# Order of the directions, TensorE's subtracts and the ends of two small steps, in a mixing and spatial attention kernel on one core

## The edit

The order of the four directions becomes (1,1), (1,-1), (0,1), (1,0): the vertical direction, the only one that TensorE subtracts, comes last of four in each shift. With it `PE_SUBTRACTS` becomes (2,7), (3,3), (4,3), (5,3), (5,7): TensorE now takes the vertical shift 3 of step 2 and the vertical shift 1 of step 3 in place of the vertical shift 3 of steps 3 and 4. `DVE_SUBTRACTS` keeps its numbers, so that in steps 0 and 1 VectorE has the horizontal plane (330 elements) where it had the diagonal (1,-1) (396), and GpSimd the other way round. The two last moves of differences stand behind copy (4,4), not ahead of it. Steps 0 and 1 end as steps 2 and 3 do: TensorE forms m3 - m1 after piece 5 and after piece 7 of the mixing, ScalarE bends after copy (1,1) and after copy (2,1), and VectorE finishes before x2 of step 1 and before x1 of step 2, with one instruction for each of the two images. The PSUM banks of step 1 are dealt anew to keep bank 1 free. The buffers `u` are allocated in the order of the planes, so their places in SBUF change with it. The edits to the counts of semaphores that follow from this, and the move of `step` ahead of the mixing loop, are left out of the diff where they repeat it.

```diff
-    DIRS = ((1, 1), (1, 0), (1, -1), (0, 1))
+    DIRS = ((1, 1), (1, -1), (0, 1), (1, 0))
-    SMALL_NEXT = (2, 3, 4, 5, 0, 1, 2, 3)
+    SMALL_NEXT = (2, 3, 4, 5, 0, 3, 4, 2)
-    STEP_BANK = {2: 4, 3: 2, 4: 2}
+    STEP_BANK = {0: 1, 1: 2, 2: 4, 3: 2, 4: 2}
-    PE_SUBTRACTS = [(3, 5), (4, 5), (4, 1), (5, 1), (5, 5)]
+    PE_SUBTRACTS = [(2, 7), (3, 3), (4, 3), (5, 3), (5, 7)]
-    DIFFERENCES_AFTER = {(2, 6): [0], (3, 1): [1], (3, 6): [2], (4, 3): [3, 4]}
+    DIFFERENCES_AFTER = {(2, 6): [0], (3, 1): [1], (3, 6): [2], (4, 4): [3, 4]}
-    BEND_AFTER = {(3, 2): (2, 0), (4, 2): (3, 0), (5, 5): (4, 1)}
+    BEND_AFTER = {(1, 1): (0, 0), (2, 1): (1, 0), (3, 2): (2, 0), (4, 2): (3, 0), (5, 5): (4, 1)}
-    FINISH_BEFORE = {3: [("m", 2), ("x", 2)], 4: [("x", 2), ("m", 3)], 5: [("m", 4), ("m", 5)]}
+    FINISH_BEFORE = {1: [("x", 2)], 2: [("x", 1)], 3: [("m", 2), ("x", 2)], 4: [("x", 2), ("m", 3)], 5: [("m", 4), ("m", 5)]}
-    BENT = range(2, T - 1)
+    BENT = range(T - 1)
+    STEP_PARTS = [1, 1, 2, 2, 1]
+    STEP_AFTER_PIECE = {5: 0, 7: 1}
@@ the places of the last step follow the new order
-        m3_last = u[1][:, 0:4].rearrange("p y g x -> p (y g x)")
-        product_last = [m1[(T - 1) % 2]] + [u[j][:, 0:3].rearrange("p y g x -> p (y g x)") for j in (0, 2, 4)]
+        m3_last = u[3][:, 0:4].rearrange("p y g x -> p (y g x)")
+        product_last = [m1[(T - 1) % 2]] + [u[j][:, 0:3].rearrange("p y g x -> p (y g x)") for j in (0, 1, 4)]
@@ bend
-                at = step_px(t, b)
+                at = step_px(t, b)[:, 0:min(BANK, pixels(t))]
@@ multiply
-                if j == ND and t in BENT and t - 1 in BENT:
-                    dve.wait_ge(stepped, 2 * (t - BENT[0]))
+                if j == ND and t in BENT and t >= 1:
+                    dve.wait_ge(stepped, sum(STEP_PARTS[:t]))
@@ finish
+                if pixels(t) < BANK:
+                    for g in range(S_IMGS[t][1] - S_IMGS[t][0]):
+                        last = nc.vector.scalar_tensor_tensor(
+                            att_px(t)[:, :, g], packed(m1[t % 2], t)[:, :, g], 4.0, packed(step_px(t, b), t)[:, :, g],
+                            ALU.mult, ALU.add)
+                    last.then_inc(att_ready, 1)
+                    return
@@ step, now ahead of the mixing
+            def step(t):
+                if t == 0:
+                    pe.wait_ge(minus_ready, 1)
+                pe.wait_ge(compared, n_compared(NP - 1, t))
+                n = min(BANK, pixels(t))
+                for b in range(STEP_PARTS[t]) if t < T - 2 else [1]:
+                    half = slice(b * BANK, b * BANK + n)
+                    for weights, m in ((minus, m1[t % 2]), (ident, m3)):
+                        last = nc.tensor.matmul(step_px(t, b)[:, 0:n], weights[:], m[:, half],
+                                                start=weights is minus, stop=weights is ident)
+                    last.then_inc(stepped, 1)
@@ the mixing loop
                 last.then_inc(mixed, 1)
+                if i in STEP_AFTER_PIECE:
+                    step(STEP_AFTER_PIECE[i])
```

More of the change, by code:

```diff
@@ L277, in n_att @@
         def n_att(t):
-            return t + 1 + len([i for i in BENT if i <= t])
+            return t + 1 + len([i for i in range(2, T - 1) if i <= t])
         def n_att_strip(s):
             t = AFTER[s]
-            first_half = t in BENT and AFTER_ROW[s] <= S_ROWS[t][0] + SR
+            first_half = t in range(2, T - 1) and AFTER_ROW[s] <= S_ROWS[t][0] + SR
             return n_att(t) - (1 if first_half else 0)
@@ L315, in wait_slot @@
             held = {}
-            for t0 in range(max(0, t - 1), t + 1):
+            for t0 in range(max(0, t - 2), t + 1):
                 for j0 in range(NP if t0 < t else j):
@@ L322, in wait_slot @@
                 if t0 < t and t0 in BENT:
-                    held[STEP_BANK[t0]] = held[STEP_BANK[t0] + 1] = ("step", t0)
+                    for b in range(-(-pixels(t0) // BANK)):
+                        held[STEP_BANK[t0] + b] = ("step", t0)
             for j0, t0 in dict.fromkeys(held[bank] for bank in banks_of(j, t) if bank in held):
@@ L429, in n_stepped @@
         def n_stepped(t, b):
-            return 2 * (t - BENT[0]) + (b + 1 if t < T - 2 else 1)
+            return sum(STEP_PARTS[:t]) + (b + 1 if t < T - 2 else 1)
         block = ctx.enter_context(nc.Block())
@@ L550, in _ @@
             pool.wait_ge(u_ready, n_subtracts)
-            pool.wait_ge(u_moved, PE_SUBTRACTS.index((t, 1)) + 1)
+            pool.wait_ge(u_moved, PE_SUBTRACTS.index((t, 3)) + 1)
             for j, out in enumerate(product_last):
@@ L874, in _ @@
                 difference(i)
[L876 to L884, removed]
             def convolve_direct(s):
```

## What the kernel has to compute

```python
for shift in (1, 3):
    o1 = dwconv(cen, k1, shift)      # cen minus the neighbour on one side, 4 directions
    o2 = dwconv(cen, k2, shift)      # cen minus the neighbour on the other side
    outs.append(min(o1 * o2, over the 4 directions))
att = max(outs) + mean(outs)
out = cen * sigmoid(conv1x1(conv3x3_depthwise(att))) + cen
```

## The kernel as it stood

| what | value |
|---|---|
| median of 3 runs | 104.37 us (103.74 to 104.5) |
| the profiled execution | 103.87 us |
| its span, first to last instruction | 102.1 us |
| granted TensorE clock | 1.00 of full speed (2.4 GHz) throughout |
| busy in the span | VectorE 89.9 us, GpSimd 86.7, TensorE 83.3, ScalarE 54.4 |

### Profiler output for the unedited kernel

The page is one execution under the profiler, slowest core; times in us unless marked ns, Lnnn a source line. Parts: engine busy times, 40 slices in busy tenths (PEclk is TensorE's granted clock), DMA queues, the critical chain, the costliest instruction groups (busy, mean ns, idle before and its releaser), DMA issues.

```text
span 102.1 us, 2342 instructions
## 1 busy us (share of the span) xinstructions
PE 83.3 (82%) x924; PEld 43.2 (42%) x924; DVE 89.9 (88%) x129; ACT 54.4 (53%) x94; POOL 86.7 (85%) x79
## 2 busy tenths in 40 slices
PE   4997899999999659494998759997355988969970
PEld 2196788777787322222322212324021224413430
DVE  6044699999999999999999999999799999999970
ACT  3201455555576573945756995198674314708620
POOL 6400999999999999999999999999999999877600
PEclk9999999999999999999999999999999999999999
DMA  3999500000000079920039930203988535960085
GB/s 45 353 290 394 185 6 0 6 0 6 0 3 6 0 137 172 250 99 0 0 65 234 260 100 6 103 0 75 232 268 278 117 70 116 231 129 6 0 316 198
DMA packets 7306, 12.14 MB, mean 119 GB/s; under 512 B 800, under 2 KB 2816, under 8 KB 7296
## 3 DMA queue, kind: packets, MB, share of 16 engines
q1 hardware_dynamic: 6768, 10.93, 39.1%
q10 hardware_dynamic: 528, 1.07, 3.4%
HBM read 3.22 MB, written 2.10 MB: 52 GB/s over the span
## 4 chain that ended last, share of the span: by engine, by line
DVE 51%; PE 20%; POOL 11%; issue 6%; ACT 5%; DMA 4%; POOLq 0%; DVEq 0%; ACTq 0%
DVE slots L705 19%; DVE m L723 17%; PE slots L927 8%; POOL u L235 8%; DVE m L702 6%; PE slots L893 5%; DMA early<-in_first_dram 4%; PE acc L868 3%; ACT slots L599 2%; POOL m L527 2%; PE acc L812 2%; PE slots L812 2%; DVE u L235 1%; POOL early L399 1%; ACT early L625 1%
## 5 line engine op out<-in xcount | busy, mean ns | idle before, releaser
L235 POOL TENSOR_TENSOR u<-cen 128x1056 f32<-128x1056 f32 (+9 forms) x38 | 65.0, 1771 | 6.4 <-DVE u L235 6.4
L599 ACT ACTIVATE slots<-u 128x1024 f32<-128x1024 f32 (+2 forms) x43 | 32.0, 762 | 25.8 <-POOL u L235 16.9
L705 DVE TENSOR_TENSOR slots<-slots,u 128x1024 f32<-128x1024 f32 (+2 forms) x33 | 29.6, 895 | 0.9 <-ACT slots L599 0.9
L723 DVE TENSOR_TENSOR m<-slots,m 128x1024 f32<-128x1024 f32 (+1 forms) x27 | 25.7, 952 | 0.9
L822 PE MATMUL acc<-early 128*32 128x256 f32 (+1 forms) x512 | 24.8, 353 | 0.9 <-DVE cen L693 0.6
L822 PEld LDWEIGHTS acc<-early 128*32 128x32 f32 x512 | 19.9, 110 | 5.6 <-DVE cen L693 0.9
L927 PE MATMUL acc<-early,wc 128*32 128x512 f32 x120 | 13.7, 595 | 5.0 <-DMA early<-att 3.8
L868 PE MATMUL acc<-cen,eye 128*128 128x512 f32 (+1 forms) x16 | 8.5, 612 | 5.1 <-ACT cen L585 2.2
L927 PEld LDWEIGHTS acc<-early,wc 128*32 128x32 f32 x120 | 3.7, 109 | 14.5 <-issue 12.5
L585 ACT ACTIVATE cen<-acc 128x256 f32<-128x256 f32 (+1 forms) x18 | 5.5, 364 | 6.4 <-PE acc L812 5.6
L927 PE MATMUL slots<-early,wc 128*32 128x512 f32 (+1 forms) x96 | 7.9, 486 | 1.0 <-issue 1.0
(11 more groups left out here) (56 smaller groups left out, 76.3 us busy)
## 6 DMA issues: line engine op xcount, KB each, us to landing
early<-att SPq DMA_DIRECT2D x20, 204.0 KB, 3.7
early<-in_x_dram SPq DMA_DIRECT2D x4, 256.0 KB, 6.4
out_dram<-early SPq DMA_DIRECT2D x2, 512.0 KB, 3.7
early<-eye SPq DMA_DIRECT2D x1, 816.0 KB, 7.1
early<-in_g_weight_dram SPq DMA_DIRECT2D x3, 256.0 KB, 7.6
out_dram<-early SPq DMA_DIRECT2D x3, 256.0 KB, 2.1
early<-att SPq DMA_DIRECT2D x5, 136.0 KB, 4.9
early<-in_first_dram SPq DMA_DIRECT2D x2, 320.0 KB, 4.7
```

Of the source, the lines that this page charges most:

```text
L235: return eng.tensor_tensor(u[j][:, r0 - base:r1 - base, g], cen[:, PAD + r0:PAD + r1, g, left:left + wide], cen[:, PAD + r0 - dy:PAD + r1 ...
L599: nc.scalar.activation(slot_px(j, t), ahead(j, t), ACT.Copy).then_inc(u_copied, 1)
L705: nc.vector.tensor_tensor(slot_px(j, t), slot_px(j, t), here(j, t), ALU.mult).then_inc(multiplied, 1)
L723: nc.vector.tensor_tensor(dst, one, m[:, 0:n], ALU.max).then_inc(compared, 1)
```

## Forecast, written ahead of the run

VectorE was taken to lead, GpSimd less than a plane ahead. Att's first half 0.7 us earlier (83.1) plus the unchanged 18.3 tail gives span 101.4; plus 1.77 around it, 103.2; plus 0.50 to the median, 103.7 (range 103.2 to 104.2).

## Measured

Change in run time: -0.54%.

The changed kernel takes 103.81 us (median of 22 runs, 102.79 to 105.59), the kernel before 104.15 us (median of 22 beside it, 103.64 to 104.65). The ratio is 0.9946, 95% interval 0.9925 to 0.9967: 0.56 us faster (0.34 to 0.78), within 1%. The forecast was 103.7 from a median of 104.37, a ratio of 0.9936. A second set of 12 runs gave 0.9941 (0.9909 to 0.9974).

The account below looks back on a forecast made before the run.

Parts of the forecast that it names:

- What bounds: Whole kernel: VectorE leads, busy 89.9 of 102.1 us, with GpSimd (86.7) less than a plane ahead.
- The saving of the new ends: Ends of steps 0 and 1: two 160-element instructions (0.56 us) replace 1.42 us of VectorE, saving 1.7 us in all.
- What they make wait: Steps 1 and 2: VectorE loses 0.95 us ahead of m2 of step 1 and 0.5 ahead of m1 of step 2.
- GpSimd: GpSimd's subtractions: step 2 starts at 24.66, (2,0) takes about 2.5 us instead of 3.02, plane (4,2) ready at 65.9 as before.
- Rival B: GpSimd's (2,0): no exclusion with VectorE, stays at 3.02 us; gain only 0.15, time 104.2; chance 0.20 shared with another rival.
- rival C: GpSimd's planes: price goes by the place of `u`, not direction; +1.5 us up to (4,2), time 105.2; chance 0.15.
- Step 4: VectorE's 0.55 us lead almost all eaten at m3 by copy (4,2)'s chain; 0.57 gap ahead of m4 goes, m4 at 73.2.
- rival A: VectorE's own pace holds: chain at (4,2) comes 0.4 us or more earlier, 0.55 and 0.57 kept; time 103.25; chance 0.23.
- The tail and the last step to the median: After att's first half: tail unchanged at 18.3 us; median of the runs 0.50 us above the profiled execution.

Follow-up runs that it names:

- short_subs: Kernel before with VectorE's subtractions (0,4) and (1,4) cut to one of eight rows; they took 1.02 and 0.84 us, GpSimd's (2,0) 2.50; no kernel time given.
- order_only: Changed kernel with the old three-instruction ends of steps 0 and 1, keeping new order, TensorE subtracts and later moves; ratio 0.9948 to the kernel before.
- parts_moved: Changed kernel with two of VectorE's five copies for the last strip given to GpSimd through ScalarE's share; ratio 1.0006 to the kernel before.

## Review

### Why the prediction was right, point by point

- **What bounds.** Right: VectorE leads. From m2 of step 2 to m3 of step 4 it took 36.73 and 36.70 us in the two profiles of the changed kernel, and 36.69 in the kernel before, without a gap of note.
- **The saving of the new ends.** Right in size: two instructions of 160 elements took 0.23 + 0.31 = 0.54 us from start to end (0.56 forecast); step 2 began 2.18 us earlier after t0, one finish of 0.46 of it still due.
- **What they make wait.** The sum was right, the places only half. Piece 5 ended at 20.62 and not at 21.1 (21.37 less the 0.25 by which this execution began earlier). The prediction's 14.68 for the start of piece 4 and 3.34 us a piece were misread: in the kernel before the 384 matmuls of 256 columns, which are pieces 4 to 9, start at 13.82 (the row stands below) and take 20.94 us, 3.49 a piece, so that piece 5 ended near 20.8 there. So the 0.95 us ahead of m2 of step 1 didn't come: copy (1,2) was done at 22.77, inside VectorE's subtraction, which ran until 22.93. Ahead of m1 of step 2 1.27 came in place of 0.5, since piece 7 ended as forecast (28.94, forecast 28.95 for this start) and VectorE was there earlier. Forecast 1.45 in all, measured 1.27. That the sum is near is partly luck: piece 4 was put 0.86 too late and a piece 0.15 too short, which cancels for the most part by piece 7 and not by piece 5.
- **GpSimd.** Right: step 2 began at 24.07 (24.4 forecast for this start), (2,0) took 2.50, (4,2) was ready at 65.3 (65.65). Rival B is excluded by short_subs, and by order_only, where VectorE's subtraction of 560 elements (23.23 to 24.47) meets (2,0) again and (2,0), begun at 23.83, takes 2.99; rival C by the unchanged prices of (1,-1) at 2.11 and of the vertical planes at 2.44 to 2.46.
- **Step 4.** Right in the gap, wrong in the wait. The gap of 0.57 went. But the forecast had VectorE 0.54 early at m2 of step 2 and all but 0.09 of it eaten at m3 by the chain from copy (4,2). The two profiles show it 0.40 and 0.10 early at m2 and still 0.36 and 0.09 early at m3: next to nothing was eaten, in part because (4,2) came 0.31 and 0.24 earlier than forecast. A smaller lead that was kept gave much the same m3 as a larger lead that was to be lost. That is luck, and it is the mechanism of rival A, with a smaller lead.
- **The tail and the last step to the median.** I let the tail stay at 18.3 us. From the start of att's first half to the end it measured 18.46 and 18.27 in the two profiles of the changed kernel, so at most 0.16 of the difference lies there: VectorE's second finish comes 1.31 and 1.16 after the first half's start in place of 1.07, because its difference stands on TensorE behind strip 4, whose window lands at 78.5. The term that was mis-sized is the step from the profile to the median, which I had put at 0.50 us for both kernels. It was 0.28 for the kernel before and 1.02 and 0.42 for the changed one. Att's first half is 0.75 to 1.01 us earlier in the profiles where I said 0.7, the time 0.56; where a median execution loses the rest no trace shows.

The row of pieces 4 to 9 in the kernel before:

```profile
13.82 20.94 PE L822 MATMUL acc<-early 128*32 128x256 f32 x384
```

The two rows of the wait in the tail, strip 4's convolution and the difference of step 4 on TensorE:

```profile
78.50 2.78 PE L942 MATMUL acc<-early,wc 128*32 128x512 f32 x24 [1.20 <-DMA early<-att]
81.21 1.12 PE L847 MATMUL slots<-m,minus 128*128 128x512 f32 x2
```

VectorE had written what this difference reads by 80.57 (the first part of x7, 79.88 + 0.69), so it stood 0.64 us behind the convolution; in the kernel before it began at 81.88, 0.05 after that part of x7 ended.

### What to carry to other kernels

Work taken off the leading engine counts only as far as the next chain that ends at the same point: here one edit in ScalarE's order (a copy ahead of moves that wait) was worth about half the gain, and 1.7 us less on VectorE 0.3 to 0.6 in the profiles and nothing clear in the times, because the work that replaced it was put into TensorE's unbroken mixing, behind which ScalarE's in-order queue stands. Look for VectorE instructions that take far longer than others of their shape: here each of them ended just after a GpSimd instruction that was already running, and the wait didn't show as idle time. When a helper's result gets later, look at which queue waits for it in order, even if the result itself isn't urgent.

### What the runs showed of the hardware

- VectorE's and GpSimd's subtractions exclude each other: a 70-element instruction took 1.02 us and ended 0.09 after GpSimd's, one of 560 elements ended 0.60 after it, each twice to 0.01 us. A copy of 272 elements a partition from SBUF to SBUF took 2.29 us beside a GpSimd instruction of 2.22, and 0.29 to 0.34 beside its short copies or alone.
- GpSimd's price goes by the direction, not by elements or place: 1056 elements took 2.50 for (1,1), 2.11 for (1,-1), 1.95 for (0,1), and 1024 took 2.46 for the vertical, in either place in SBUF. Why is open.
- TensorE's granted clock fell for a time in the middle of three of the fourteen profiles. In parts_moved it was on the mean 0.66 of full speed between 75 and 80 us, so at 1.2 GHz for part of this stretch, after 2.48 us in which TensorE had waited for a window; the changed kernel waited 2.62 us at the same place and kept 2.4 GHz.

```profile
75.00:80.00 5.00, 4.69 (x29) 0.66 0.77 232
```

  What such a fall costs can be read from the executions: of 29 of the kernel before, the 15 with a mean granted clock of 0.99 or more have a median of 103.95 us, the 8 with 0.975 or less 104.81. Of the changed kernel's 22, 11 with 0.99 or more have a median of 103.56, and the two with 0.967 took 105.51 and 105.59, its two longest. So a part of the changed kernel's wider spread (up to 105.59, against 104.65 before) goes with the clock; why the clock falls in some executions is open.
